# Negated row maxima and their low parts on GpSimd, ahead of its masks, instead of on DVE

### Which function is being tuned?

```python
mod = (_silu(L0_c) @ L0_wmod).reshape(L0_c.shape[0], 6, 1, -1)
sa, ca, ga, sb, cb, gb = (mod[:, 0], mod[:, 1], mod[:, 2], mod[:, 3], mod[:, 4], mod[:, 5])
...
h = _layernorm(x, axis=-1) * (1 + ca) + sa
x = x + ga * _L0_attn_ref(h, ...)      # scores / sqrt(16), causal, softmax, @ v, @ Wo.T + bo
h = _layernorm(x, axis=-1) * (1 + cb) + sb
x = x + gb * _L0_ffn_ref(h, ...)       # h @ W_base.T + b_base + routed LoRA experts
```

### What was edited?

The two DVE operations of `dve_neg_max` go. GpSimd makes three in their place (it negates into the high part, negates `MB` in place, and subtracts), with a semaphore between each and the next, in slots 5 and 11 and ahead of the mask of the slot. As `MB` is now read and written by GpSimd, DVE's first maximum of a group waits until the negation of two groups earlier is done.

```diff
@@ -332,7 +332,7 @@
         s_mxf = [sem(f"s_mxf{h}") for h in range(2)]
         s_st_ = [sem(f"s_st_{h}") for h in range(2)]
         s_ex = [sem(f"s_ex{h}") for h in range(2)]
-        s_nmh, s_nm, s_mtp, s_mtd = sem("s_nmh"), sem("s_nm"), sem("s_mtp"), sem("s_mtd")
+        s_nmh, s_nmn, s_nm, s_mtp, s_mtd = sem("s_nmh"), sem("s_nmn"), sem("s_nm"), sem("s_mtp"), sem("s_mtd")
         s_mask = sem("s_mask")
         s_pv, s_oe, s_otp, s_rd, s_od = (sem(n) for n in ("s_pv", "s_oe", "s_otp", "s_rd", "s_od"))
         s_pj, s_half = sem("s_pj"), sem("s_half")
@@ -691,6 +691,8 @@
             jj, s = (k // 3) % 2, k % 3
             bank_ = MX[ring_bank["max", 4 * b + o, k, h]]
             wait_apart(dve, [s_mx[h]], at(b, 48, 12 * o + k + 1))
+            if k % 6 == 0 and 8 * b + 2 * o + k // 6 > 1:
+                dve.wait_ge(s_nm, 8 * b + 2 * o + k // 6 - 1)
             for qb, off in MAX_PARTS[s]:
                 n = (qb + 1) * 128
                 last = nc.vector.tensor_tensor_reduce(
@@ -698,16 +700,6 @@
                     scale=1.0, scalar=NEG, op0=ALU.add, op1=ALU.max,
                     accum_out=MB[:, k // 6, h, QB * jj + qb:QB * jj + qb + 1])
             last.then_inc(s_mxf[h], 1)
-
-        def dve_neg_max(dve, b, e):
-
-            dve.wait_ge(s_mxf[0], at(b, 48, 6 * e + 6))
-            dve.wait_ge(s_mxf[1], at(b, 48, 6 * e + 6))
-            dve.wait_ge(s_mtp, at(b, 8, e))
-            nc.vector.tensor_scalar(NM[:, :, 0, :], MB[:, e % 2, :, :], -1.0, None, ALU.mult).then_inc(s_nmh, 1)
-            dve.wait_ge(s_nmh, at(b, 8, e + 1))
-            nc.vector.scalar_tensor_tensor(NM[:, :, 1, :], MB[:, e % 2, :, :], -1.0, NM[:, :, 0, :].bitcast(F32),
-                                           ALU.mult, ALU.subtract).then_inc(s_nm, 1)
 
         def dve_out(dve, b, g):
 
@@ -782,8 +774,6 @@
                     dve_aux(dve, b, kind, arg, fill, oo)
             if not final:
                 dve_max(dve, b, o + 1, k, max_heads(k)[1])
-            if k % 6 == 5 and not final:
-                dve_neg_max(dve, b, 2 * (o + 1) + k // 6)
             if k == 11 and final:
                 dve_out(dve, b, 2 * o)
             if o >= 0:
@@ -806,6 +796,18 @@
                     dve_xhat(dve, n, 0, tt)
 
 
+        def pool_neg_max(pool, b, e):
+
+            for h in range(2):
+                pool.wait_ge(s_mxf[h], at(b, 48, 6 * e + 6))
+            pool.wait_ge(s_mtp, at(b, 8, e))
+            nc.gpsimd.tensor_scalar(NM[:, :, 0, :], MB[:, e % 2, :, :], -1.0, None, ALU.mult).then_inc(s_nmh, 1)
+            pool.wait_ge(s_nmh, at(b, 8, e + 1))
+            nc.gpsimd.tensor_scalar(MB[:, e % 2, :, :], MB[:, e % 2, :, :], -1.0, None, ALU.mult).then_inc(s_nmn, 1)
+            pool.wait_ge(s_nmn, at(b, 8, e + 1))
+            nc.gpsimd.tensor_tensor(NM[:, :, 1, :], MB[:, e % 2, :, :], NM[:, :, 0, :].bitcast(F32), ALU.subtract)\
+                .then_inc(s_nm, 1)
+
         def pool_mask(pool, b, o, k):
 
             gi, jj = k // 6, (k // 3) % 2
@@ -838,6 +840,8 @@
             final = last and o == 3
             if last and o == 2 and k == 0:
                 pool_losel(pool)
+            if k % 6 == 5 and not final:
+                pool_neg_max(pool, b, 2 * (o + 1) + k // 6)
             if k % 3 == 2 and o >= 0:
                 pool_mask(pool, b, o, k)
             for kind, arg, fill, oo in ended(o, k, last):
```

### What did one profiled run look like?

The page is one execution under the profiler, slowest core; times in us unless marked ns, Lnnn a source line. Parts: engine busy times, 40 slices in busy tenths (PEclk is TensorE's granted clock), DMA queues, the critical chain, the costliest instruction groups (busy, mean ns, idle before and its releaser), DMA issues.

```text
span 568.9 us, 12782 instructions
## 1 busy us (share of the span) xinstructions
PE 521.8 (92%) x4556; PEld 364.4 (64%) x4556; DVE 453.3 (80%) x1495; ACT 311.5 (55%) x611; POOL 189.1 (33%) x368
## 2 busy tenths in 40 slices
PE   3778799999999999999999999999997988999995
PEld 0566675666676566667666676654653676878884
DVE  4758789889988988997998888796842789788754
ACT  6611467666666766766767666685852352314040
POOL 2250143422323522332353232235733781323200
PEclk9989699999999999999999999996987998999998
DMA  8727534673672947738366495586672542405022
GB/s 279 266 85 113 74 43 76 134 113 62 92 95 39 128 119 94 93 64 108 55 88 95 65 114 75 90 147 192 227 256 88 171 111 44 138 6 154 13 75 74
DMA packets 47062, 61.96 MB, mean 109 GB/s; under 512 B 8821, under 2 KB 24501, under 8 KB 46999
## 3 DMA queue, kind: packets, MB, share of 16 engines
q1 hardware_dynamic: 43702, 50.91, 47.9%
q0 software_dynamic: 3296, 10.23, 5.1%
HBM read 26.91 MB, written 8.66 MB: 63 GB/s over the span
## 4 chain that ended last, share of the span: by engine, by line
PE 63%; DVE 11%; DMA 5%; issue 4%; POOL 3%; ACT 3%; SPq 1%; ACTq 0%; DVEq 0%; POOLq 0%
PE bank L486 14%; PE bank L465 11%; PE bank L1068 10%; PE bank L409 9%; PE bank L490 8%; PE bank L425 5%; DVE bank L696 3%; PE bank L476 2%; DMA X<-in_x 2%; ACT PR L650 1%; DMA KS<-KE 1%; PE bank L1061 1%; POOL PR L815 1%; SPq L916 1%; PE bank L448 1%
## 5 line engine op out<-in xcount | busy, mean ns | idle before, releaser
L696 DVE CUSTOM_DVE_ANT_0 bank<-bank,tri 128x512 f32<-128x512 f32 (+3 forms) x512 | 241.2, 512 | 40.6 <-PE bank L409 36.9
L650 ACT ACTIVATE PR<-bank 128x512 f32<-128x512 f32 (+1 forms) x384 | 192.2, 529 | 87.3 <-PE bank L425 83.9
L815 POOL TENSOR_SCALAR_AFFINE_SELECT PR<-PR 128x256 f32<-128x256 f32 x256 | 98.6, 422 | 260.5 <-ACT PR L650 260.5
L409 PE MATMUL bank<-KS,QS 48*128 48x512 f32 (+3 forms) x512 | 143.0, 340 | 8.9 <-DVE MB L696 3.5
L425 PE MATMUL bank<-QS,KS 50*128 50x512 f32 (+3 forms) x512 | 137.9, 354 | 4.1 <-DMA QS<-MT 2.5
L486 PE MATMUL bank<-HT,WQ 64*128 64x512 f32 (+1 forms) x372 | 109.7, 404 | 2.4 <-DVE HT L1579 2.3
L486 PE MATMUL bank<-HT,WK 64*128 64x512 f32 (+1 forms) x372 | 108.8, 403 | 0.0
L409 PEld LDWEIGHTS bank<-KS,QS 48*128 48x128 f32 x512 | 88.2, 190 | 30.3 <-issue 13.7
L425 PEld LDWEIGHTS bank<-QS,KS 50*128 50x128 f32 x512 | 81.9, 190 | 18.8 <-ACT PR L650 9.5
L465 PE MATMUL bank<-PR,V 128*17 128x512 f32 (+3 forms) x1024 | 85.3, 453 | 1.2 <-POOL PR L815 1.2
L696 DVE DVE_READ_ACCUMULATOR2_ANT MB<- 128x1 f32 x512 | 71.8, 140 | 0.0
(11 more groups left out here) (137 smaller groups left out, 560.9 us busy)
## 6 DMA issues: line engine op xcount, KB each, us to landing
QS<-QE SPq DMA_DIRECT2D x90, 128.0 KB, 4.4
KS<-KE SPq DMA_DIRECT2D x90, 128.0 KB, 6.5
ao_dram<-AO SPq DMA_DIRECT2D x16, 256.0 KB, 3.1
AON<-ao_dram POOLq DMA_DIRECT2D x4, 1024.0 KB, 6.3
wm_late<-in_wmod POOLq DMA_DIRECT2D x8, 512.0 KB, 7.6
X<-in_x SPq DMA_DIRECT2D x16, 256.0 KB, 3.5
out<-T SPq DMA_DIRECT2D x16, 256.0 KB, 2.0
XH<-in_x SPq DMA_DIRECT2D x3, 1024.0 KB, 7.3
```

The costliest lines, as they stand in the source:

```text
L409: mm = nc.tensor.matmul(MX[ring_bank[entry]][:, off:off + n], QS[rows(h, 48), f, j, qb * 128:(qb + 1) * 128], KS[rows(h, 48), f, j, 0:n], ...
L650: nc.scalar.activation(PR[:, gi, 2 * h + jj, FILL_OFF[s]:FILL_OFF[s] + n], ST[h][:, 0:n], ACT.Exp, scale=HD ** -0.5).then_inc(s_ex[h], 1)
L696: last = nc.vector.tensor_tensor_reduce(out=bank_[:, off:off + n], in0=bank_[:, off:off + n], in1=tri[:, L - n:L], scale=1.0, scalar=NEG, ...
L815: last = nc.gpsimd.affine_select(out=part, in_=part, compare_op=ALU.is_ge, fill=0.0, base=0, pattern=[[0, 2], [1, 128]], channel_multiplie ...
```

### How long did it take before?

| | |
|---|---|
| time, median of 3 | 571.83 us (570.91 to 573.73) |
| the profiled execution | 570.63 us, span 568.9 us |
| busy: PE, DVE, ACT, POOL | 521.8 (92%), 453.3 (80%), 311.5 (55%), 189.1 (33%) us |
| row maxima, L696 on DVE | 241.2 us in 512 operations, 71.8 us in reading the accumulators |
| exponentials, L650 on ACT | 192.2 us in 384 operations |
| masks, L815 on POOL | 98.6 us in 256 operations |
| idle of PE waiting for DVE's maxima, 48 to 414 us | 3.5 us at matmuls, 8.3 us at weight loads |

### What was expected?

TensorE was taken to set the pace up to about 417 us, DVE close behind. 571.8 - 1.5 + 2.5 + 2.1 = 574.9 us, taken as 574.0 us since TensorE's waits let DVE catch up; range 568.5 to 580.5.

### Did it help?

Run time went up by 3.7%.

The changed kernel takes 591.72 us (median of 4 runs, 589.38 to 594.96) against 571.42 us (median of 4) for the kernel before: a ratio of 1.0374, 95% interval 1.0329 to 1.042. That is 3.7% slower, where no change within 0.5% had been forecast as the likeliest case. The profiled execution took 591.11 us, with a span of 589.4 us (568.9 before) and a mean granted TensorE clock of 0.933 (0.964 before). Of the experiment that keeps TensorE at work, the profiled execution was a slow one of 589.58 us (median 580.38 us), so only its local rows are read.

What follows compares the result with a forecast made beforehand.

Steps and rivals of the forecast that it cites:

- no change within 0.5%: Whole kernel: a time within 0.5% of the kernel before, chance 0.43, against slower 0.40 and faster 0.17.
- the relief of DVE: Up to about 417 us, DVE gets rid of 0.69 us 32 times, 22 us, for a gain of 1.5 us.
- Little of that is on the chain: Of DVE's 22 us of moved work, little is on the chain: TensorE waits for DVE's maxima 12 us in all.
- the price of the work: Three dependent GpSimd operations ahead of the mask: 0.25 to 0.3 us each, 0.9 us with the waits between them.
- the ordinary products: Products with V: slack of 0.85 to 1.07 us used up, perhaps 0.1 us waiting at some 26, 2.5 us lost.
- the masks start within 0.1 us of DVE's last maximum: GpSimd's masks start that close to DVE's last maximum, so the three operations, 0.9 us, come on top.
- three second units: Three times the mask is on the chain, next batch's low part behind it: 0.7 us each, 2.1 us lost.

### Why was the prediction wrong?

The forecast was 574.0 us, with 568.5 to 580.5 us as its range; the kernel took 591.72 us, a ratio of 1.0374 to the kernel before.

**The main cause.** In the second unit of a batch, GpSimd's mask now waits for DVE's last row maximum and for three small operations. TensorE, which waits for this mask and for work behind it, idles 1.27 us; its granted clock falls from 2.4 to 1.2 GHz, and it does ten microseconds of the following work at the lower level (granted clock 0.52 in 196 to 206 us, 1.00 before). In batch 2 it fell only behind a second idle time of 1.42 us, and for some seven microseconds. Each of three such places loses 1.8 us to the late mask and 2.75 to 3.07 us after it, 14.1 us of the 20.5 us that the span grew by. With the negations of these three units and of the same unit of the last batch given back to DVE, 4 of 32, the ratio fell from 1.0374 to 1.0126, and the three places lost nothing. That the later part is the clock's was shown by five otherwise useless matmuls put where TensorE idled, at three places, with all waits kept: the 1.8 us stayed, and the 2.75 to 3.07 us vanished (-0.03 and 0.02 us) at the two places where the clock then held. At the remaining one, where it fell later, 1.56 us were lost. That kernel's ratio was 1.0136; 7.1 us of its gain lie at the three places, and 4.0 us in the last batch, where nothing had been added, for a reason that stays open.

**Right: that the relief of DVE is worth little.** "Little of that is on the chain" held, and even the gain of 1.5 us that I put in was not found. With the same three operations on GpSimd but behind the mask, ordinary units took as long as before within 0.02 us, though DVE was relieved just as much. The relief itself was also smaller than the 22 us forecast: the two operations had taken 19.2 us in all, and DVE was 16.1 us less busy.

**Right: the price of the work.** I estimated 0.9 us for three operations with the waits between; they take 0.85 us at most places, and 1.12 us at the three that mattered. The Trainium skill, "Perfetto Trace Analysis", on GpSimd's instructions, advises to time them by the spacing of their starts rather than by the reported duration. Here the two differ: the reported durations, 0.26, 0.25 and 0.22 us, add up to 0.73 us, the starts to 0.85 us, with the semaphores between.

**Right in sum, not in shape: the ordinary products.** I said that the slack of 0.85 to 1.07 us would be used up and that some 0.1 us would be left at each of 26 products, 2.5 us. It was used up, with TensorE idle for 0.24 to 0.27 us at six products. Six transposes slipped by 0.30 to 0.35 us each in batches 0 to 2, 1.9 us, and the others by about nothing. That the sum came near is in part luck.

**Wrong, the step that failed first: "the masks start within 0.1 us of DVE's last maximum", applied everywhere.** It was read at ordinary units. In the second unit of a batch the exponentials ended at 188.65 us and the last maximum at 189.34 us, since DVE has a conversion of the next input between its two maxima there. The new wait cost 0.7 us on top of operations that took 1.12 us. I took 0.7 us as lost at each of these places; 1.8 us were, before any effect of the clock. The wait is what makes the work cost anything: with the wait for the maxima alone, and all arithmetic left on DVE, the kernel took 577.88 us (ratio 1.0135), and with three operations of the same size on GpSimd and no wait 572.37 us (1.002, within its noise), as they ran while GpSimd was idle. Both together are 1.0374, more than the two apart.

**Wrong, and larger: no term for TensorE's clock.** I counted a wait of TensorE as its own length. Before the change, TensorE already idled 0.66 us in this stretch, between small matmuls, and the clock stayed at 1.00; the profile before showed drops elsewhere (0.60 in 58 to 68 us), which I did not price. The term left out was 2.75 to 3.07 us at each of three places, more than the idle time that set it off.

**Wrong: a place not counted.** I counted three second units, for the three batches whose successor's input is prepared. In the last batch 9.4 us went between the transposes of its second and fourth unit, where products with V waited for masks 1.34, 0.43 and 1.47 us and then each took 2.34 us. Giving back the negation of that batch's second unit leaves 6.0 us of it. Which share is the wait and which the clock was not tried, nor why the part after the attention is 4.2 us shorter than before. The kernel with the added matmuls, which has none in this batch, lost 5.5 us here, so this share is not a fixed one.

**What is left with the operations behind everything.** Behind mask and low part the kernel still took 577.04 us (1.0107): in the second unit GpSimd's next low part comes later, ScalarE waits for it, and TensorE idles 1.20 us instead of 0.66 us. Behind the mask alone it was 580.14 us (1.0183).

### What carries over to other kernels?

When work moves to an engine with much idle time, look at what its next instruction waits for now, and what it will wait for with the new work ahead of it in the queue: a wait inherited from the moved work can cost more than the work. Check this in the tightest stretch, not in the ordinary one. Where TensorE already idles between small matmuls, price a further wait by the work that would follow at the lower clock as well, here 2.75 to 3.07 us for 1.3 us of idle time.

### What did the runs show of the hardware?

- The granted clock fell after TensorE had idled 1.27 us in a stretch of small matmuls, at two places; at a third, after 1.26 us, the next 16 products still ran at the higher level, and it fell behind a further 1.42 us. 0.66 us in the same stretch left it at 1.00. With 1.34 us of matmuls in the first gap it held at two places of three, although the idle time of 1.42 us followed.
- 16 products with V took 1.27 us at 2.4 GHz and 2.34 us at 1.2 GHz.
- GpSimd's negations of 128x16 elements stood 0.34 us apart from start to start, semaphore included; on DVE it was 0.37 us from the start of the negation to that of the next operation in ordinary units, and 0.21 us at 189.43 us. GpSimd's three operations took 0.85 us up to the next instruction, DVE's two 0.69 us from start to end.
